# Two-layer attention and expert kernel: attention keys stacked during the first experts, the two samples run one behind the other, and the second sample's queries placed by six transfers through DRAM

## The chip, the cores and the metric

The kernel runs on 8 cores of one Trainium2 chip. Each core has five engines with queues of their own: TensorE (PE, with its weight loads PEld), VectorE (DVE), ScalarE (ACT), GpSimd (POOL) and SyncE (SP), which here issues every transfer. The 16 samples of the batch are shared out, two to a core, and the cores don't talk to each other. The metric is the device time in microseconds of the slowest core.

## What is computed

```python
x = x + L0_xattn(ctx, ctx, layernorm(x), ssm_kernel, D)   # causal convolution of outer products k*v, read by q
x = x + L0_ffn(layernorm(x), ...)                          # 16 experts, top 2 weighed by a sigmoid, and 2 shared ones
x = x + L1_xattn(layernorm(x), ctx, mask, mask, Wq, bq, Wk, bk, Wv, bv)
x = x + L1_ffn(layernorm(x), W_fc, W_proj)                 # ternary weights, squared relu, rms norm

def L1_xattn(target, source, ...):                         # 16 heads of 8 channels, 256 positions
    q = Wq @ target + bq; k = Wk @ source + bk; v = Wv @ source + bv
    dot = mask * (q . k / sqrt(8)) - (1 - mask) * 1e6
    return (softmax(dot) * mask) . v
```

A sample of x is 128 channels (partitions) by 256 positions. Results are kept close to float32: float32 matmuls run as products of a high and a low part, and attention scores as bf16 products of queries and keys split in three parts each.

## The kernel before

The program is raw: each engine runs a list of instructions written out by hand and waits on semaphores. A core holds two samples, b = 0 and 1. The stages that the change touches:

**Experts.** `product` (its matmuls are at L1186) makes the gate and up products of expert j for both samples; ACT applies the gelu (L640), DVE makes the hidden row y (`hidden`, L864), PE the output (`second`, L1224), and DVE adds the weighed output to x (`weigh`, L874). The loop over j = 2..17 runs first(j+2), then second(j). For the experts in HELPED, ACT and POOL weigh and add sample 1 in a separate tile, which DVE adds at the end (`add_helped`). SP loads weights into a ring of 7 (`weights_load`, issued once second(j-7) is done), ACT makes the rounded high part (L585), POOL the low part (L486). Beside the experts DVE works off 28 steps that prepare the ternary weights of the last layer (`ternary`: magnitude L926, total L928, mean L930, limit L933, above L935), laid out by expert in three tables, from expert 6 to expert 16; POOL then scales them (L552, four instructions on 128x1024), and two "sign" and two "signed" steps follow in the attention.

**Keys.** PE makes the keys of both samples in one matmul, ACT adds the bias (L616), POOL multiplies by the mask (L516) during the first expert. ACT and POOL split them in three bf16 parts at experts 6 to 13. After the last weight load and the mask rows (23 small transfers), SP writes the parts to DRAM (`spill`, L319, three transfers of 128 KB) and reads them back into kz, 48 rows for the even and 48 for the odd heads (`stack`, L328, six transfers, 768 KB in all).

**Queries.** After the experts come the statistics and norm of both samples (L961 to L349), the query projection (L1263), and the split in three parts by DVE (L978, L982, L985) and ACT (L687, L690). PE places them by selection matmuls (`place_pairs`, L1278, three for each of 8 pairs and each sample), ACT copies each pair to qs (`stack_pair`, L695).

**Scores.** Pass one finds each row's maximum: 32 matmuls `maxima(g)` (L1293, 16 for each sample), each reduced by DVE (L989); POOL splits the negated maxima, PE turns them, ACT copies them into qs. Pass two, `scores2(i)` (L1318), makes the 32 score tiles for ACT's exponentials (L714), and `gather` (L1340) multiplies by the values. PE's order is 14 maxima, and then for each i: maxima(14+i), scores2(i), a gather or a turn. Three banks hold maxima, so maxima(g) waits for reduction g-3. Then `fold` divides and adds to x, sample 0 and then 1, norm 3 follows, and the last layer.

`keep_warm` fills PE's wait with idle matmuls (L1076, L1077).

## Time and profile before

| | us |
|---|---|
| median of 3 runs (lowest, highest) | 159.62 (158.69, 160.25) |
| the profiled execution | 159.29 |
| its slowest core, 3: first to last instruction | 157.5 |
| spans of the 8 cores | 154.1 to 157.5 |

Busy shares on core 3: PE 86%, DVE 69%, ACT 61%, POOL 46%. A row of the profile is one group of instructions: start and duration in microseconds, engine, line, operation, result <- operands with their sizes, how many, and in brackets the idle time ahead of it with what ended it. Core 3's times are used unless another core is named. TensorE's granted clock is 1.00 at 2.4 GHz and 0.50 at 1.2 GHz.

### The profile page before, as it was taken

The page shows a single profiled execution, that of the slowest core. Times are in us where ns is not written, and L with a number is a line of the kernel's source. Part 1 is how long each engine was busy: PE and PEld are TensorE (multiplying, and loading weights), DVE is VectorE, ACT ScalarE, POOL GpSimd, SP SyncE. Part 2 cuts the span into 40 slices and gives each one's busy share as a digit, 9 for nine tenths or more (in the row PEclk, how much of TensorE's full clock was granted, in tenths as well). Part 3 has the DMA queues.
Part 4 walks back from the last instruction along what each step waited for, and adds up shares of the span by engine and source line. Part 5 has one row for each costly group of instructions (what it writes and reads, how often), then busy time and mean ns, then how long its engine had stood idle before and what let it go on. Part 6 is the DMA issues. An engine that isn't in the chain of part 4 may idle for free.

```text
span 157.5 us, 3836 instructions; the slowest of 8 cores (154.1 to 157.5 us)
## 1 busy us (share of the span) xinstructions
PE 134.8 (86%) x1054; PEld 99.2 (63%) x1054; DVE 108.9 (69%) x234; ACT 96.7 (61%) x190; POOL 73.2 (46%) x120
## 2 busy tenths in 40 slices
PE   5999999787999999999771746997999997899771
PEld 4776775586988999999551334753344332778661
DVE  3826455638454699999996624799677986965962
ACT  5774972379565999653003240368978999856850
POOL 3055169779564799995069200234222410101740
PEclk9999999999999999999997585599999999999998
DMA  3999978920543655601413110000000000000001
GB/s 120 223 303 315 319 264 297 341 79 4 173 126 100 192 178 149 189 3 44 111 23 69 69 54 2 0 4 0 0 6 2 0 4 2 4 0 0 0 2 67
DMA packets 6377, 15.12 MB, mean 96 GB/s; under 512 B 742, under 2 KB 2037, under 8 KB 6005
## 3 DMA queue, kind: packets, MB, share of 16 engines
q1 hardware_dynamic: 6357, 14.88, 31.1%
q8 instruction: 9, 0.15, 0.4%
q14 instruction: 11, 0.09, 0.2%
HBM read 14.21 MB, written 0.67 MB: 94 GB/s over the span
## 4 chain that ended last, share of the span: by engine, by line
PE 58%; DMA 10%; SPq 8%; ACT 8%; issue 7%; DVE 6%; DVEq 1%; ACTq 0%
PE bank L1186 12%; DMA kz<-att_k_dram 7%; PE bank L1293 6%; PE bank L1224 6%; PE bank L1318 4%; PE bank L1097 4%; PE bank L1340 4%; PE bank L1278 3%; SPq L428 3%; PE bank L1076 2%; DMA att_k_dram<-kpart 2%; PE bank L1095 2%; PE bank L1077 2%; ACT work L714 2%; SPq L328 2%
## 5 line engine op out<-in xcount | busy, mean ns | idle before, releaser
L486 POOL TENSOR_TENSOR w_low<-w_raw,w_high 128x512 fp32r<-128x512 f32 x18 | 23.6, 1314 | 11.6 <-ACT w_high L585 11.6
L989 DVE TENSOR_REDUCE mx<-bank 128x2 f32<-128x512 f32 x32 | 21.1, 687 | 10.0 <-PE bank L1293 9.7
L1186 PE MATMUL bank<-x_high,w_high 128*128 128x256 f32 x72 | 23.1, 321 | 1.0 <-DVE y L864 1.0
L1186 PE MATMUL bank<-x_high,w_low 128*128 128x256 f32 x72 | 20.4, 284 | 0.0
L1186 PE MATMUL bank<-x_low,w_high 128*128 128x256 f32 x72 | 20.3, 283 | 0.0
L1224 PE MATMUL bank<-w_raw,y 128*128 128x256 f32 x72 | 18.5, 381 | 0.8 <-DVE y L864 0.5
L714 ACT ACTIVATE work<-bank 128x512 f32<-128x512 f32 x32 | 17.3, 601 | 2.1 <-PE bank L1318 1.5
L1076 PE MATMUL bank<-warm 128*128 128x256 bf16 x63 | 16.2, 297 | 1.6 <-DVE warm L765 1.6
L1293 PE MATMUL bank<-kz,qs 128*128 128x512 bf16 x32 | 13.4, 436 | 3.5 <-DMA kz<-att_k_dram 3.5
L1077 PE MATMUL bank<-warm 128*128 128x256 bf16 x63 | 16.2, 296 | 0.0
L1186 PEld LDWEIGHTS bank<-x_high,w_high 128*128 128x128 f32 x72 | 13.7, 191 | 1.9 <-issue 1.5
L1224 PEld LDWEIGHTS bank<-w_raw,y 128*128 128x128 f32 x72 | 12.4, 190 | 2.6 <-issue 1.6
L1186 PEld LDWEIGHTS bank<-x_low,w_high 128*128 128x128 f32 x72 | 13.7, 191 | 0.3
L558 POOL TENSOR_SCALAR mpt<-mx 128x8 bf16<-128x8 f32 x8 | 2.3, 286 | 24.8 <-DVE mx L989 24.8
L1186 PEld LDWEIGHTS bank<-x_high,w_low 128*128 128x128 f32 x72 | 13.7, 190 | 0.0
L640 ACT ACTIVATE gl<-bank,small 128x256 f32<-128x256 f32 x18 | 8.5, 474 | 8.0 <-PE bank L1186 6.0
L1318 PE MATMUL bank<-qs,kz 128*128 128x256 bf16 x64 | 11.8, 274 | 1.4 <-ACT work L714 1.2
L864 DVE SCALAR_TENSOR_TENSOR y<-bank,small,gl 128x256 f32<-128x256 f32 x18 | 8.5, 478 | 5.6 <-PE bank L1186 5.2
L585 ACT CAST w_high<-w_raw 128x512 fp32r<-128x512 f32 x18 | 10.9, 614 | 0.5 <-DMA w_raw<-in_experts 0.5
L695 ACT CAST qs<-bank 96x256 bf16<-96x256 f32 x16 | 5.4, 372 | 9.3 <-PE bank L1278 9.3
L874 DVE SCALAR_TENSOR_TENSOR x_all<-bank,cw,x_all 128x256 f32<-128x256 f32 x22 | 9.9, 476 | 1.5 <-PE bank L1224 1.5
L552 POOL TENSOR_TENSOR front<-front,t_scale 128x1024 bf16<-128x1024 bf16 x4 | 7.5, 1906 | 7.1 <-DVE front L935 7.1
(193 smaller groups left out, 317.9 us busy)
## 6 DMA issues: line engine op xcount, KB each, us to landing
w_raw<-in_experts SPq DMA_DIRECT2D x18, 384.0 KB, 3.4
front<-in_toeplitz SPq DMA_DIRECT2D x8, 256.0 KB, 6.4
front<-in_w_fc SPq DMA_DIRECT2D x1, 1024.0 KB, 4.8
front<-in_w_proj SPq DMA_DIRECT2D x1, 1024.0 KB, 8.4
pick_q<-in_pick_q SPq DMA_DIRECT2D x1, 576.0 KB, 10.3
att_k_dram<-kpart SPq DMA_DIRECT2D x3, 128.0 KB, 2.7
kz<-att_k_dram SPq DMA_DIRECT2D x2, 192.0 KB
ctx_t<-in_ctx_t SPq DMA_DIRECT2D x1, 256.0 KB, 3.3
```

Of the source, the lines that this page charges most:

```text
L486: nc.gpsimd.tensor_tensor(w_low[:, s, :], w_raw[:, j % WR, 0:WU], w_high[:, s, :].bitcast(F32), ALU.subtract).then_inc(w_low_ok, 1)
L585: nc.scalar.copy(w_high[:, j % WS, :], w_raw[:, j % WR, 0:WU]).then_inc(w_high_ok, 1)
L640: nc.scalar.activation(gl[:, j % 2, :], bank[:, j % 2, 0:T], ACT.Gelu, bias=bcol[:, 0, expert(j):expert(j) + 1]).then_inc(gl_ok, 1)
L714: nc.scalar.activation(probs[:, g % (2 * RING), :], bank[:, 3 + g % 3, :], ACT.Exp).then_inc(probed, 1)
L874: nc.vector.scalar_tensor_tensor(out=x_all[:, b, :], in0=bank[:, out_bank(j), L * b:L * b + L], scalar=cw[:, b, CT + expert(j):CT + expert ...
L989: nc.vector.tensor_reduce(mx[:, u, i % KB, :, i // KB], bank[:, g % 3, :].rearrange("p (e s) -> p e s", e=2), AX_X, ALU.max).then_inc(redu ...
L1076: nc.tensor.matmul(bank[:, at, 0:2 * P], warm[:, 0:P], warm[:, :], start=True, stop=True)
L1077: nc.tensor.matmul(bank[:, at, 2 * P:4 * P], warm[:, 0:P], warm[:, :], start=True, stop=True)
L1186: mm = nc.tensor.matmul(o, w[:, j % WS, c], xs[:, k, :], start=(k == 0 and n == 0), stop=(k == KB - 1 and n == 2))
L1224: mm = nc.tensor.matmul(o, y[:, j % 3, P * b:P * b + P], w_raw[:, j % WR, WU:WE], start=(j != 1 and (b == 0 or j in HELPED)), stop=(j >= S ...
L1293: nc.tensor.matmul(bank[:, g % 3, :], qs[:, n, L * b + P * k:L * b + P * k + P], kz[:, :, UNIT_PAIR[n], L * b:L * b + L], start=True, stop ...
L1318: mm = nc.tensor.matmul(bank[:, 3 + g % 3, L * k:L * k + L], kz[:, e, UNIT_PAIR[n], L * b + P * k:L * b + P * k + P], qs[:, n, L * b:L * b ...
```

## The change

- Keys: DVE adds bias and mask in one instruction ahead of the first expert; ACT and POOL split them there. SP spills them ahead of weight load 7 and stacks them around loads 7 to 9. The parts lie in DRAM in reversed order, so that a transfer's source is one run of 24, 16 or 8 rows where it was 3 or 2 blocks of 8. The mask rows go between later weight loads; their POOL steps are split up.
- Experts: the ternary steps run from expert 4 to 14 (same 28 steps), "signed" ahead of fold(0). HELPED takes experts 14 and 15 too. Expert 17's output for sample 1 gets a bank of its own, and a semaphore of its own for sample 0.
- Sample 0 is weighed, normed, projected and split (now all by DVE) first; then sample 1's helped sum, statistics and norm. ACT loads the Sqrt table after its last gelu and the Exp table after both roots, ahead of the pair copies.
- PE places the pairs of sample 0 alone, four ahead of the first maxima and four between them. It projects sample 1 after maxima(2); DVE splits it between its first three reductions; SP writes the three parts to DRAM (64 KB each) and reads them into qs by six transfers (384 KB), for which maxima(16) and scores2(16) wait (`q2_in`).
- Last stage: ACT keeps two ternary tiles ahead of the high part of sample 0 and one behind root 1; PE turns the ternary tiles ahead of the norm of sample 0.

The three ternary tables are left out of the diff, as are declarations.

```diff
-SLOTS_K = (0, 0, 0, 1, 1, 2)
+SLOTS_K = (2, 1, 0, 1, 0, 0)
...
-HELPED = tuple(range(4, 14))
+HELPED = tuple(range(4, 16))
...
+ADDS += [(NE - 2, 0), (NE - 1, 0), (NE - 2, 1), (NE - 1, 1), ("helped", 1)]
...
-PLACED_FIRST = 5
-STACKS = B * PAIRS
+PLACED_FIRST = 4
...
+PLACES = {2 * i - 6: i for i in range(PLACED_FIRST, STACKS)}
...
-            q.dma_start(dram[n].rearrange("c a l -> a c l"), parts[:, n, :]).then_inc(spilled, DMA)
-    def stack(q, dram, stacked):
...
-        for e in range(2):
-            for at, n in RUNS:
-                step = SLOTS_K[at + 1] - SLOTS_K[at] if n > 1 else 0
-                start = dram[SLOTS_K[at], 0, PAIRS * e]
-                src = bass.AP(start.tensor, start.offset, [[step * HD * H * BL, n], [H * BL, HD], [1, PAIRS * BL]])
-                q.dma_start(kz[SR * e + HD * at:SR * e + HD * (at + n), e], src).then_inc(stacked, DMA)
...
+    def stack(q, dram, e, stacked):
+        for slot, n in RUNS:
+            start = dram[2 - SLOTS_K[slot], 0, PAIRS * e]
+            src = bass.AP(start.tensor, start.offset, [[H * BL, HD * n], [1, PAIRS * BL]])
+            at = SR * e + HD * slot
+            q.dma_start(kz[at:at + HD * n, e], src).then_inc(stacked, DMA)
...
-            for j in range(WR, NE):
-                weights_load(j)
-            sp.wait_ge(aug_step, AUG_STEPS)
-            for t, slots in enumerate((SLOTS_Q, SLOTS_K)):
+            sp.wait_ge(k_parts, 1)
+            spill(sp, kpart, att_k_dram, k_spilled)
+            sp.wait_ge(k_spilled, SPILLED)
+            sp.wait_ge(kz_clear, 2)
+            stack(sp, att_k_dram, 0, k_stacked)
+            weights_load(WR)
+            weights_load(WR + 1)
+            stack(sp, att_k_dram, 1, k_stacked)
+            weights_load(WR + 2)
...
+            sp.wait_ge(aug_step, AUG_STEPS)
+            mask_out(0, SLOTS_Q)
+            weights_load(WR + 3)
+            mask_out(1, SLOTS_K)
             sp.dma_start(aug_dram[:, 1, 0], aug[:, 1, 0, :]).then_inc(aug_out, DMA)
-            sp.wait_ge(kz_clear, 2)
+            weights_load(WR + 4)
+            weights_load(WR + 5)
...
+                weights_load(WR + 6 + b)
...
-            sp.wait_ge(k_parts, 1)
-            spill(sp, kpart, att_k_dram, k_spilled)
-            sp.wait_ge(k_spilled, SPILLED)
-            stack(sp, att_k_dram, k_stacked)
+            for j in range(WR + 8, NE):
+                weights_load(j)
+            for part, ready in enumerate((q_high, q_mid, q_parts)):
+                sp.wait_ge(ready, 2)
+                sp.dma_start(att_q_dram[part].rearrange("c a l -> a c l"), qpart[:, part, L:BL]).then_inc(q_spilled, DMA)
+            sp.wait_ge(q_spilled, SPILLED)
+            for slot, n in RUNS:
+                for e in range(2):
+                    start = att_q_dram[SLOTS_Q[slot], 0, PAIRS * e]
+                    src = bass.AP(start.tensor, start.offset, [[H * L, HD * n], [L, PAIRS], [1, L]])
+                    at = SR * e + HD * slot
+                    sp.dma_start(qs[at:at + HD * n, :, L:BL], src).then_inc(q2_in, DMA)
...
-            for j in range(1, WS):
-                weights_low(j)
+            weights_low(1)
+            weights_low(2)
+            pool.wait_ge(d_added, 1)
+            pool.wait_ge(k_high, 1)
+            nc.gpsimd.tensor_tensor(rest[:, 1, :], qkf[:, :], kpart[:, 0, :], ALU.subtract).then_inc(k_rest, 1)
...
-            pool.wait_ge(mask_in, DMA)
-            pool.wait_ge(k_biased, 1)
-            nc.gpsimd.tensor_tensor(qkf[:, :], qkf[:, :], mask_all[:, :], ALU.mult).then_inc(kf_ok, 1)
+            pool.wait_ge(k_mid, 1)
+            pool.wait_ge(k_rest, 1)
+            nc.gpsimd.tensor_tensor(kpart[:, 2, :], rest[:, 1, :], kpart[:, 1, :], ALU.subtract).then_inc(k_parts, 1)
+            weights_low(3)
...
+            for n in range(PARTS):
+                mask_part(0, n)
...
+                if j - WS < PARTS:
+                    mask_part(1, j - WS)
...
-            act.wait_ge(kv_done, 1)
-            nc.scalar.activation(qkf[:, :], bank[:, KEY_BANK, :], ACT.Identity, bias=bqk[:, 1:2]).then_inc(k_biased, 1)
-            for b in range(B):
-                norm_root(act, 1, b)
+            act.wait_ge(kf_ok, 1)
+            nc.scalar.copy(kpart[:, 0, :], qkf[:, :]).then_inc(k_high, 1)
...
+            norm_root(act, 1, 0)
+            act.wait_ge(k_rest, 1)
+            nc.scalar.copy(kpart[:, 1, :], rest[:, 1, :]).then_inc(k_mid, 1)
+            norm_root(act, 1, 1)
...
-                if j == 6:
-                    act.wait_ge(kf_ok, 1)
-                    nc.scalar.copy(kpart[:, 0, :], qkf[:, :]).then_inc(k_high, 1)
-                if j == 8:
-                    act.wait_ge(k_rest, 1)
-                    nc.scalar.copy(kpart[:, 1, :], rest[:, 1, :]).then_inc(k_mid, 1)
+                if j + 3 == NE:
+                    act.wait_ge(table_ok, 2)
+                    nc.scalar.activation(table[:, :], epsc[:, :], ACT.Sqrt).then_inc(table_ok, 1)
...
-            for b in range(B):
-                act.wait_ge(qf_ok, b + 1)
-                nc.scalar.copy(qpart[:, 0, L * b:L * b + L], qkf[:, L * b:L * b + L]).then_inc(q_high, 1)
-            for b in range(B):
-                act.wait_ge(q_rest, b + 1)
-                nc.scalar.copy(qpart[:, 1, L * b:L * b + L], rest[:, 0, L * b:L * b + L]).then_inc(q_mid, 1)
...
+                units = slice(c, PAIRS, PAIRS // UH) if b else slice(UH * c, UH * c + UH)
...
+                stack_pair(n)
+            maxima(0)
...
+            ternary_kept(0)
+            ternary_kept(1)
             split_high(0)
-            for n in range(4):
-                ternary_kept(n)
+            ternary_kept(2)
             norm_root(act, 3, 1)
+            ternary_kept(3)
             split_high(1)
...
+            dve.wait_ge(kv_done, 1)
+            dve.wait_ge(mask_in, DMA)
+            nc.vector.scalar_tensor_tensor(out=qkf[:, :], in0=bank[:, KEY_BANK, :], scalar=bqk[:, 1:2], in1=mask_all[:, :],
+                                           op0=ALU.add, op1=ALU.mult).then_inc(kf_ok, 1)
...
+            def weigh(j, b):
+                dve.wait_ge(used if b or j < NE - 1 else last_used, j + 1 if b or j < NE - 1 else 1)
...
-            for j in range(SH, NE):
...
+            for j in range(SH, NE - 2):
+                hidden(j + 2)
...
+                for b in range(1 if j in HELPED else B):
+                    weigh(j, b)
...
-                if j == HELPED_AFTER:
-                    add_helped()
...
-            for b in range(B):
-                dve.wait_ge(weighed, ADDS.index((NE - 1, b)) + 1)
-                nc.vector.bn_stats(stat6[:, 2, b, :], x_all[:, b, :]).then_inc(stat_ok, 1)
-            for b in range(B):
-                dve.wait_ge(stat_ok, 2 * B + b + 1)
-                nc.vector.bn_aggr(mv[:, 2, b, :], stat6[:, 2, b, :]).then_inc(mean_ok, 1)
...
-            for b in range(B):
-                norm_apply(dve, 2, b)
-            dve.wait_ge(wq_scaled, 2)
...
+            weigh(NE - 2, 0)
+            weigh(NE - 1, 0)
+            dve.wait_ge(weighed, ADDS.index((NE - 1, 0)) + 1)
+            norm_stats(2, 0)
+            norm_mean(dve, 2, 0)
+            weigh(NE - 2, 1)
+            norm_apply(dve, 2, 0)
+            weigh(NE - 1, 1)
...
+                elif step == 1:
+                    dve.wait_ge(qf_ok, b + 1)
+                    nc.vector.tensor_copy(qpart[:, 0, cols], qkf[:, cols]).then_inc(q_high, 1)
...
+                elif step == 3:
+                    dve.wait_ge(q_rest, b + 1)
+                    nc.vector.tensor_copy(qpart[:, 1, cols], rest[:, 0, cols]).then_inc(q_mid, 1)
...
+            dve.wait_ge(wq_scaled, 2)
+            for step in range(QUERY_STEPS):
+                query(0, step)
+            add_helped()
+            dve.wait_ge(weighed, len(ADDS))
+            norm_stats(2, 1)
+            norm_mean(dve, 2, 1)
+            norm_apply(dve, 2, 1)
+            for g in range(NS):
+                reduce_maxima(g)
+                for step in range(2 * g, min(2 * g + 2, QUERY_STEPS)):
+                    query(1, step)
...
+            for m in range(2):
+                ternary("signed", m)
...
-            for m in range(2):
-                ternary("signed", m)
...
+                if j == NE - 1:
+                    outputs_read(pe, j - 2)
...
+                    if j == NE - 1 and b == 0:
+                        mm.then_inc(last_used, 1)
...
-            keep_warm(14, 0)
+            keep_warm(8, 0)
...
-            for b in range(B):
...
+            project(0)
+            keep_warm(7, 0)
...
+                if b:
+                    pe.wait_ge(q2_in, STACKED)
+                else:
+                    pe.wait_ge(q_stacked, n + 1)
...
-                    pe.wait_ge(q_stacked, 2 * PAIRS)
+                    pe.wait_ge(q_stacked, PAIRS)
+                if g == H:
+                    pe.wait_ge(q2_in, STACKED)
...
+                if g == QUERY_AFTER:
+                    project(1)
...
-            turn(3, 0, xt4_turned, 7)
             for n in range(4):
                 turn_ternary(n)
+            turn(3, 0, xt4_turned, 7)
```

## Rows read from the trace of the kernel before

**Rows 1.** Cores: span, granted clock.

```profile
core 0: 154.2 us, clock 0.960
...
core 2: 156.5 us, clock 0.971
core 3: 157.5 us, clock 0.953
```

**Rows 2.** The chain that ended last, core 3: start, us, what.

```profile
76.79 3.76 DMA att_k_dram<-kpart
...
84.14 11.34 DMA kz<-att_k_dram
```

**Rows 3.** Timeline of PE, core 0.

```profile
92.45 1.49 PE L1293 MATMUL bank<-kz,qs 128*128 128x512 bf16 x3
```

**Rows 4.** Timeline, core 3, last expert to first maxima.

```profile
77.50 1.10 PE L1224 MATMUL bank<-w_raw,y 128*128 128x256 f32 x4 [0.53 <-DVE y L864]
...
80.17 7.50 POOL L552 TENSOR_TENSOR front<-front,t_scale 128x1024 bf16<-128x1024 bf16 x4 [7.07 <-DVE front L935]
...
80.61 4.03 SPq L328 DMA_DIRECT2D kz<-att_k_dram  x6
...
82.42 1.28 ACT L343 ACT_TABLE_LOAD   x1 [7.82 <-DVE mv L964]
...
84.38 1.54 DVE L349 TENSOR_SCALAR xn<-x_all,mv,rstd 128x256 f32<-128x256 f32 x1
...
86.07 1.19 PE L1263 MATMUL bank<-xn,small 128*128 128x256 f32 x2 [4.41 <-DVE xn L349]
...
95.82 1.44 PE L1293 MATMUL bank<-kz,qs 128*128 128x512 bf16 x3 [3.46 <-DMA kz<-att_k_dram]
```

**Rows 5.** Timeline, core 3, start of the experts.

```profile
35.15 1.28 POOL L516 TENSOR_TENSOR qkf<-qkf,mask_all 128x512 f32<-128x512 f32 x1 [0.27 <-POOL aug L509]
35.21 1.31 DVE L897 TENSOR_TENSOR pick<-countf,best_atf 128x64 f32<-128x64 f32 x1
...
37.05 0.36 PE L1186 MATMUL bank<-x_high,w_high 128*128 128x256 f32 x1 [0.95 <-DVE y L864]
```

**Rows 6.** Costly groups, core 3: busy, mean ns | idle before.

```profile
L989 DVE TENSOR_REDUCE mx<-bank 128x2 f32<-128x512 f32 x32 | 21.1, 687 | 10.0 <-PE bank L1293 9.7
```

**Rows 7.** Transfers issued: count, KB each, us to landing.

```profile
att_k_dram<-kpart SPq DMA_DIRECT2D x3, 128.0 KB, 2.7
```

**Rows 8.** Timeline of PE and ACT, core 3, exponentials' start.

```profile
107.84 0.38 PE L1293 MATMUL bank<-kz,qs 128*128 128x512 bf16 x1
...
107.23 1.28 ACT L714 ACT_TABLE_LOAD   x1 [0.60 <-PE bank L1318]
...
114.53 0.60 ACT L714 ACTIVATE work<-bank 128x512 f32<-128x512 f32 x1 [0.51 <-PE bank L1318]
```

**Rows 9.** Timeline of DVE and ACT, core 3, last reduction to norm 3.

```profile
122.14 0.69 DVE L989 TENSOR_REDUCE mx<-bank 128x2 f32<-128x512 f32 x1 [0.17 <-PE bank L1293]
...
129.98 0.18 DVE L1034 BATCH_NORM_AGGREGATE mv<-stat_last 128x2 f32<-128x6 f32 x1
130.50 1.23 DVE L940 TENSOR_TENSOR front<-front 128x2048 uint16<-128x2048 uint16 x1 [0.34 <-issue]
...
132.08 1.28 ACT L343 ACT_TABLE_LOAD   x1
...
134.04 0.41 DVE L349 TENSOR_SCALAR xn<-x_all,mv,rstd 128x256 f32<-128x256 f32 x1
```

**Rows 10.** Windows, core 3: us, PE, PEld, DVE, ACT, POOL busy, granted clock, DMA.

```profile
85.00:91.40 6.40, 4.22 (x13) 2.57 (x14) 4.71 (x9) 1.54 (x4) 2.67 (x2) 0.50 0.23 74
...
95.00:101.60 6.60, 5.78 (x21) 3.79 (x22) 3.96 (x6) 1.47 (x4) 1.06 (x5) 0.50 0.00 0
```

**Rows 11.** Window, core 3, no engine: granted clock, DMA share, GB/s.

```profile
89.00:95.00 6.00, 0.78 0.12 49
```

**Rows 12.** Timeline of DVE, core 2.

```profile
85.22 1.54 DVE L349 TENSOR_SCALAR xn<-x_all,mv,rstd 128x256 f32<-128x256 f32 x1
```

177 lines of the change are left out of this document (83 added, 94 removed).

## The prediction

> **What bounds the kernel now.** I read the cores first. Spans differ by 3.4 us: core 0 takes 154.2, core 3 157.5 [rows 1]. Then the chain of core 3, which sets the time: between the experts and the attention it holds two transfers, the keys' spill (3.76 us after its last issue) and their stacking (11.34 us after its last issue) [rows 2]. The timeline shows what waits: PE is idle 3.46 us ahead of the first maxima at 95.82 [rows 4]. On core 0 the first maxima start at 92.45, held by the queries alone [rows 3]. From there to the end it is 61.7 us on both cores (154.2 - 92.45, 157.5 - 95.82), though their clocks differ. So the keys cost the slowest core 3.4 us at most. What would come next is the path of the queries: experts' end (PE, 77.50), norm (the Sqrt table load at 82.42, 1.28 us; xn at 84.38), projection (86.07), split, placing [rows 4]. Later, PE and ACT bound the second pass, and a chain over ACT and DVE the norm and the last layer.
>
> The profiled execution took 159.29 us, 1.8 more than core 3's span, and 0.2% less than the median of 159.62. I sum against 157.5, in core 3's times.
>
> **Start of the experts.** DVE takes the keys' bias and mask on itself, about 0.7 us like its other 512-element instructions [rows 6], while it would wait for the convolution's last sums: nothing. POOL's mask product at 35.15 goes. With it may go what it does to DVE: the 128x64 comparison at 35.21 lasted 1.31 us, to the end of the POOL instruction, and y behind it left PE idle 0.95 us [rows 5]. Against that, the third key part (about 1.2 us on POOL) now runs near the norm of sample 1, which may end 0.3 later. I take -0.5 (bounds -0.95 and +1.0, the latter if the norm waits a whole such instruction).
>
> SP: the spill is issued near 30, lands near 36, six stack transfers are out by about 43. Loads 7 and 8 were issued at about 40, so they lie between; load 10 slips about 0.7 behind six mask transfers. A weight has over 3 us between landing and PE's use. I put nothing on the path; cover gone, it would be up to 0.7.
>
> **End of the experts to the first maxima.** The ternary steps fill DVE until expert 14 instead of 16. By the sum of their durations (16 us, and 8 us of hidden and weigh instructions, from 51.2) DVE is through at about 75.4, and the last two outputs no longer wait as at 77.50 (0.53) [rows 4]. Sample 0 is weighed by about 77.4, its statistics are out at 78.2, the root needs no table load, and xn can start at about 78.9 against 84.38.
>
> But POOL's four scalings follow the ternary steps: 7.50 us in all, 1.9 each [rows 4]. They now run at about 76.5 to 84. The xn at 84.38 lasted 1.54 us beside them, one without them 0.41 [rows 4, 9]; it ended with a POOL instruction. So xn ends at about 80.4. The projection takes 0.7 at full clock, step 0 of the split 0.5, to 81.7. The copies and subtractions that follow each wait for POOL's instruction if they contend like xn or the comparison: done at about 85.1. Without that, four steps of 0.41 and their semaphores are done at 83.9.
>
> The Trainium skill, SBUF — State Buffer, section "Who interferes with whom", says that a DVE instruction in a two-port mode or with two SBUF inputs, and a GpSimd instruction that reads SBUF, hold the shared port in turn for their whole length. Both lengths above, 1.54 and 1.31, agree [rows 4, 5]; by the rule the split ends at 85.1, without it at 83.9.
>
> Then, ahead of ACT's first pair copy: helped sum 0.42, statistics and mean of sample 1 0.8, root 0.3, Exp table load 1.28, its instruction 0.2, the copy 0.37, with semaphores 3.6 us. This load stood at 107.23 before the first exponential [rows 8]; now the pair copies are queued behind it. First maxima: 85.1 + 3.6 = 88.7 against 95.82, 7.1 earlier (87.5 without contention).
>
> **To the second sample.** PE at half clock: maxima 0 and 1, a placing, maxima 2, the projection at 1.19 [rows 4]: 3.1 us. DVE then has step 0 (0.5), a copy (0.45), reduction 1 (0.69 [rows 6]), two steps (0.9), reduction 2, the last step (0.45): 3.6. The third spill lands 2.7 after issue [rows 7], six issues take 4.03 as for the keys [rows 4], and the last lands 2.7 after its issue, so 0.7 of issue and landing overlap: 3.1 + 3.6 + 2.7 + 4.03 + 2.7 - 0.7 = 15.5 after the first maxima, at 104.2. The 14 maxima ahead of it are through at about 102, since DVE does one in 0.69. So PE waits about 2 us for `q2_in`, a new wait, and behind it in PE's queue stands scores2(2): ACT and DVE run dry too.
>
> The landing has two ends. From below it is the spill's 2.7. From above it is the keys' 11.34. In the keys' last 6 us the transfers used 0.12 of 16 engines, two of them, at 49 GB/s [rows 11]: few engines carried long shares. The queries are half as many bytes, so on two engines 5.7. I take 2.7, since the sources are now runs of 24, 16 and 8 rows and not 3 or 2 blocks.
>
> The Trainium skill, DMA: Bandwidth & Descriptors, section on why a DMA increments its semaphore by 16, says that the slowest dimension of both sides sets how many engines take part, the largest number up to 16 that divides it on both. The share of 0.12, two engines, agrees for blocks of 2 [rows 11]; by it the new transfers get 12, 16 and 8, and the landing is near the spill's, without it up to 5.7.
>
> From maxima(16) at 107.84 to the ninth exponential at 114.53 it was 6.7 us, 1.28 of it the table load [rows 8]; now 5.4: 104.2 + 5.4 = 109.6, 4.9 earlier. The rest of the second pass keeps its pace, so its last exponential comes 4.9 earlier.
>
> **Clock.** Around the start of the attention core 3 was at half clock for 6.4 and 6.6 us [rows 10], with idle stretches ahead. After the change PE is idle about 3 us while ACT loads its table, mostly idle between maxima, and idle again at `q2_in`. If the half clock reaches into the second pass, each microsecond there costs about half. Bounds 0 and 3.3 (one stretch of 6.6); I take 0.5.
>
> **Tail.** After the last reduction (122.83) DVE did two sign steps and fold(0), whose mean was out at 130.16; ACT took it at 132.08, after the exponentials. "Signed" now stands ahead of the fold: 2.7 us (1.23 each, and gaps). The mean comes at 132.9, 0.8 after ACT is free; with a semaphore +0.9 (bounds 0 and 2.7) [rows 9]. Its table load, the root, and the second sample's columns wait for it. ACT's and PE's new order in the last layer stays under the second fold: nothing.
>
> **Slowest core.** With the keys gone it is another: core 2's xn starts at 85.22, 0.8 behind core 3's [rows 4, 12]. +0.8.
>
> Sum: 157.5 - 4.9 (which holds the -0.5) + 0.5 + 0.9 + 0.8 = 154.8, plus 1.8: **156.6 us**.
>
> **Rivals.**
> - Queries in time and full clock: DVE isn't held by POOL (-1.2), the landing or the issues are shorter (-1.5), no clock loss (-0.5). 153.4. For it speaks that the issue of 4.03 was measured on transfers of twice the bytes; against it the xn of 1.54. 0.20.
> - The change doesn't do what it says: the wait moves but the attention starts as on core 0. The keys' 3.4 go and the rest is eaten by `q2_in` and the tail: 154.2 + 0.8 + 1.8 = 156.8. It can't be told from mine by the time; its chance is in mine, 0.50 together.
> - The landing takes 5.7, two engines, as the last keys did: +3.0, 159.6, no change. 0.18.
> - Slower: the landing keeps the keys' 11.34. Row length falls from 8 KB to 512 bytes, so the number of pieces grows, and if that and not bytes sets the price, it is +8.6: 165.2. It decides from a landing 2.7 + 2.7 = 5.4 us after the last issue on, where the gain of 2.7 is spent. Against it: the keys' rate, 49 GB/s on two engines, is that of bytes. 0.07.
> - Half clock holds for a stretch of the second pass and signed costs its full 2.7: 156.6 + 2.8 + 1.8 = 161.2, slower by 1.2%. 0.05.
>
> **How the numbers follow.** A change within 1% (158.0 to 161.2 on 159.62) is about what can't be told from none. Mine is 0.50, its own range 155.0 to 158.2, from the bounds of clock, start and tail; a tenth of it lies above 158.0. Faster: 0.45 + 0.20 = 0.65; same: 0.05 + 0.18 = 0.23; slower 0.12. The range takes in mine, the first rival and the landing of 5.7, 0.88 together, and leaves out the two slower cases: 153.0 to 160.0.
>
> **What would show it.** Right: no wait for kz; first maxima near 88.7; a wait of PE for qs<-att_q_dram near maxima(16), 2 us; no table load before the first exponential and one ahead of the pair copies; xn of sample 0 lengthened by POOL; an idle ACT ahead of norm 3 of about 0.9; cores within 1.5 us of one another. Wrong: `q2_in` in before maxima(15), or over 4 us late; half clock in the second pass; PE waiting for weights 7 to 12; or the last outputs still waiting for DVE, if the ternary steps run past expert 14.

## Result and the profile after the change

The changed kernel takes 158.19 us (median of 4 runs, 157.20 to 160.30) against 159.94 for the kernel before on the same chip. The ratio is 0.9899, 95% interval 0.9851 to 0.9947: 1.0% faster. Forecast was 156.6, 1.9% faster. Runs over 1.5% above the fastest of their kernel, as that of 160.30, count as slow and are left out of every ratio here, but not of the medians. The profiled execution took 158.34 us, 1.7 us above its slowest core (1.8 before), which is now core 2.

The cores of the changed kernel: span, granted clock.

```profile
core 1: 153.3 us, clock 0.973
core 2: 156.6 us, clock 0.959
core 3: 155.9 us, clock 0.959
```

The cores are not within 1.5 us of one another; they spread over 3.3 us, almost as before [rows 1], though no core waits for `kz`. I read core 3 again, since the forecast is written in its times. First comes the start of the experts, where [rows 5] stood.

Timeline of core 3: start, us, engine, line, operation.

```profile
29.52 1.15 POOL L547 TENSOR_TENSOR kpart<-rest,kpart 128x512 bf16<-128x512 f32 x1 [0.27 <-POOL aug L543]
29.81 1.01 DVE L354 TENSOR_SCALAR xn<-x_all,mv,rstd 128x256 f32<-128x256 f32 x1
...
33.43 0.28 PE L1228 MATMUL bank<-x_high,w_high 128*128 128x256 f32 x1
```

The norm of sample 1 takes 1.01 us, where it took 0.41 in the kernel before; it lies beside GpSimd's third key part and ends 0.15 behind it (30.82 against 30.67). The first product starts 0.8 later than before on this core. (The comparison of [rows 5] is no longer held, and the first output comes 0.90 sooner behind the first product on all cores.)

Who waits in the experts, on core 2, the slowest: us in all, times, longest.

```profile
ACT w_high L613 <- DMA w_raw<-in_experts: 8.9, 7, 1.8
```

Weights come late, which the forecast had put at nothing. And on that core's chain of waits stands one of them, beside VectorE's comparisons:

```profile
58.61 5.06 DMA w_raw<-in_experts
...
76.64 0.68 DVE front L963
77.63 0.82 DVE front L963
```

Then the stretch of [rows 4], core 3, from the last comparisons to the first maxima, by engine (DVE, ACT, POOL, PE):

```profile
70.74 1.65 DVE L963 TENSOR_TENSOR front<-front,t_limit 128x512 bf16<-128x512 bf16 x1
...
77.81 0.68 DVE L963 TENSOR_TENSOR front<-front,t_limit 128x512 bf16<-128x512 bf16 x1
...
82.68 0.65 DVE L354 TENSOR_SCALAR xn<-x_all,mv,rstd 128x256 f32<-128x256 f32 x1
...
85.34 1.93 DVE L1007 TENSOR_TENSOR rest<-qkf,qpart 128x256 f32<-128x256 f32 x1
...
89.75 1.28 ACT L712 ACT_TABLE_LOAD   x1
...
91.16 1.16 ACT L717 CAST qs<-bank 96x256 bf16<-96x256 f32 x4
...
79.44 7.55 POOL L580 TENSOR_TENSOR front<-front,t_scale 128x1024 bf16<-128x1024 bf16 x4
...
78.04 1.10 PE L1268 MATMUL bank<-w_raw,y 128*128 128x256 f32 x4 [0.41 <-DVE x_all L902]
...
91.65 0.86 PE L1348 MATMUL bank<-kz,qs 128*128 128x512 bf16 x2 [2.70 <-ACT qs L717]
```

VectorE's last comparison ends at 78.49, not 75.4. The last outputs still wait for VectorE (0.41). GpSimd scales from 79.44 to 87.0; the first subtraction of the split takes 1.93 us and ends at 87.27, 0.3 behind the last of these four instructions. The pair copies stand behind the Exp table load, and the first maxima start at 91.65: 4.2 earlier than [rows 4], 2.95 later than forecast.

The second sample's queries, core 3: SP's issues, PE's `maxima(16)`, then windows with length, granted clock, DMA share and GB/s.

```profile
95.49 2.78 SPq L469 DMA_DIRECT2D att_q_dram<-qpart  x3
99.75 2.73 SPq L476 DMA_DIRECT2D qs<-att_q_dram  x6
```

```profile
105.01 0.38 PE L1348 MATMUL bank<-kz,qs 128*128 128x512 bf16 x1
```

```profile
103.80:104.00 0.20, 1.00 0.07 10
104.00:104.20 0.20, 1.00 0.00 0
```

The six issues take 2.73 us and not 4.03, and all has landed by 104.0, some 2 us behind the last issue and 1.0 ahead of `maxima(16)`. PE never waits for `q2_in`.

The end, core 3: ScalarE, PE, then two windows with the busy time of PE, PEld, DVE, ACT, POOL, granted clock, DMA.

```profile
128.98 1.28 ACT L348 ACT_TABLE_LOAD   x1 [0.75 <-DVE mv L1078]
```

```profile
137.51 0.41 PE L1195 MATMUL bank<-ident,xn 128*128 128x128 f32 x2 [2.11 <-DVE xn L354]
```

```profile
146.00:150.00 4.00, 2.49 (x18) 1.97 (x16) 3.53 (x6) 2.44 (x7) 1.95 (x3) 0.98 0.00 0
150.00:152.00 2.00, 2.00 (x11) 2.00 (x11) 0.00 (x0) 0.26 (x1) 0.00 (x0) 0.50 0.00 0
```

ScalarE waits 0.75 for fold(0)'s mean, as forecast; before the change it came to its table load straight from the exponentials [rows 9]. New is that PE stands idle 2.11 us ahead of the second turn, and that the last outputs run at half clock (0.50). In the kernel before core 3 was at full clock up to 156, behind its last output at 154.2.

### The profile page after: what moved, and what is told of

It reads as the page before. It is cut to its first block, busy times and chain, and to the rows that moved or that the text cites. A ratio compares the mean times of both kernels' runs of the same rounds, so it can differ in the third digit from the quotient of the medians.

```text
span 156.6 us, 3775 instructions; the slowest of 8 cores (153.3 to 156.6 us)
## 1 busy us (share of the span) xinstructions
PE 133.1 (85%) x1032; PEld 97.0 (62%) x1032; DVE 109.1 (70%) x237; ACT 92.9 (59%) x181; POOL 75.3 (48%) x121
## 4 chain that ended last, share of the span: by engine, by line
PE 42%; DVE 21%; issue 13%; ACT 8%; DMA 5%; POOL 4%; SPq 4%; DVEq 1%; ACTq 0%; POOLq 0%
PE bank L1348 7%; DMA w_raw<-in_experts 5%; PE bank L1228 4%; PE bank L1139 4%; PE bank L1268 4%; PE bank L1118 3%; POOL w_low L515 2%; PE bank L1119 2%; PE bank L1377 2%; PE bank L1137 2%; PE bank L1399 2%; SPq L458 2%; DVE front L963 2%; DVE y L1092 2%; DVE rest L1007 2%
## 5 line engine op out<-in xcount | busy, mean ns | idle before, releaser
L515 POOL TENSOR_TENSOR w_low<-w_raw,w_high 128x512 fp32r<-128x512 f32 x18 | 23.0, 1284 | 15.8 <-ACT w_high L613 15.0
L1018 DVE TENSOR_REDUCE mx<-bank 128x2 f32<-128x512 f32 x32 | 20.5, 685 | 4.4 <-PE bank L1348 4.0
L1118 PE MATMUL bank<-warm 128*128 128x256 bf16 x64 | 17.0, 302 | 1.6 <-DVE warm L786 1.6
L1119 PE MATMUL bank<-warm 128*128 128x256 bf16 x64 | 16.9, 302 | 0.0
L348 ACT ACTIVATE rstd<-mv,epsc 128x1 f32<-128x1 f32 x8 | 2.4, 295 | 15.8 <-DVE mv L344 13.8
L562 POOL TENSOR_TENSOR x_helped<-x_helped,scaled_out 128x256 f32<-128x256 f32 x11 | 9.6, 876 | 3.1 <-ACT scaled_out L689 3.1
L816 DVE TENSOR_TENSOR work<-bank,work 128x512 f32<-128x512 f32 x8 | 5.3, 689 | 7.5 <-ACT work L631 3.8
```

Source lines behind the costliest of these rows:

```text
L515: nc.gpsimd.tensor_tensor(w_low[:, s, :], w_raw[:, j % WR, 0:WU], w_high[:, s, :].bitcast(F32), ALU.subtract).then_inc(w_low_ok, 1)
L562: ins = nc.gpsimd.tensor_tensor(x_helped[:, :], x_helped[:, :], scaled_out[:, n % 2, :], ALU.add)
L1018: nc.vector.tensor_reduce(mx[:, u, i % KB, :, i // KB], bank[:, g % 3, :].rearrange("p (e s) -> p e s", e=2), AX_X, ALU.max).then_inc(redu ...
L1118: nc.tensor.matmul(bank[:, at, 0:2 * P], warm[:, 0:P], warm[:, :], start=True, stop=True)
L1119: nc.tensor.matmul(bank[:, at, 2 * P:4 * P], warm[:, 0:P], warm[:, :], start=True, stop=True)
```

## The stages of every kernel

All experiments are read by the same eight distances. Each is the mean over 8 cores of the time between two instructions on the timelines: start of the first product; from it to the end of the last output; to the norm of sample 0; to the first maxima; to the ninth exponential; to the last; to the norm of sample 1 ahead of the last layer; to the end.

| kernel | first product | last output | norm | first maxima | 9th exp | last exp | 2nd norm | end | slowest span | ratio to before (95%) |
|---|---|---|---|---|---|---|---|---|---|---|
| before | 32.61 | 45.95 | 5.78 | 9.74 | 18.66 | 16.94 | 8.59 | 17.48 | 157.5 | 1 |
| changed | 33.47 | 46.68 | 2.16 | 8.82 | 18.72 | 17.33 | 9.17 | 18.76 | 156.6 | 0.990 (0.985-0.995) |
| masks_late | 33.28 | 46.60 | 2.16 | 9.01 | 17.95 | 17.41 | 9.08 | 18.52 | 155.6 | 0.989 (0.985-0.993) |
| keys_late | 32.99 | 46.92 | 2.16 | 9.09 | 18.71 | 17.41 | 9.08 | 18.71 | 156.9 | 0.990 (0.985-0.995) |
| both_late | 33.32 | 46.03 | 2.16 | 8.96 | 17.68 | 17.41 | 9.08 | 18.58 | 154.8 | 0.985 (0.977-0.992) |
| fewer | 33.71 | 44.68 | 1.81 | 10.35 | 18.54 | 17.37 | 9.47 | 18.70 | 156.4 | (one run) |
| pairs_first | 33.34 | 47.05 | 2.16 | 6.36 | 18.54 | 17.45 | 9.04 | 18.89 | 154.0 | 0.982 (0.977-0.988) |
| scale_late | 33.40 | 46.81 | 2.16 | 7.13 | 20.77 | 17.30 | 9.21 | 18.55 | 156.5 | 1.003 (0.998-1.007) |
| scale_last | 33.76 | 46.90 | 2.16 | 7.35 | 18.42 | 17.37 | 9.12 | 18.88 | 154.7 | 0.981 (0.974-0.988) |
| ends_back | 32.73 | 47.28 | 2.16 | 8.80 | 18.61 | 16.94 | 8.59 | 18.04 | 155.4 | 0.982 (0.976-0.987) |
| warm_hole | 33.94 | 46.91 | 2.16 | 8.89 | 18.57 | 17.37 | 9.12 | 18.03 | 157.7 | 0.983 (0.977-0.989) |
| b_layout | 32.61 | 46.15 | 5.78 | 8.47 | 18.66 | 16.94 | 8.59 | 17.57 | 155.3 | 0.986 (0.982-0.990) |
| q_blocks | 33.66 | 47.18 | 2.16 | 8.83 | 18.70 | 17.37 | 9.12 | 18.92 | 157.0 | 0.988 (0.981-0.995) |
| best1 | 32.51 | 46.31 | 2.16 | 7.20 | 18.75 | 16.94 | 8.59 | 18.50 | 153.4 | 0.966 (0.960-0.971) |
| best2 | 32.83 | 45.28 | 2.16 | 4.71 | 18.78 | 16.94 | 8.68 | 18.24 | 148.6 | 0.947 (0.942-0.951) |
| best3 | 32.40 | 46.27 | 2.16 | 4.71 | 18.65 | 16.94 | 8.78 | 18.30 | 150.1 | 0.946 (0.942-0.950) |

How much of "first product" is chance: the changed kernel and nine others have the same computation up to it, and it still comes at 32.99 to 33.94, so differences below 1 us in this column are told by the instruction itself. In the profiled execution of warm_hole core 1 stands 1.7 us and more above the others; of it only the column "end" is used, core by core.

## Experiments

**1. Late weights: masks or keys?** All weight loads ahead of the mask transfers:

```diff
-            weights_load(WR + 2)
+            for j in range(WR + 2, NE):
+                weights_load(j)
...
-            weights_load(WR + 3)
```

> The changed kernel, with all 23 mask transfers behind the last weight load instead of between loads 10 to 15. Measure: the stretch from the first product to the end of the last output, 45.9 us on every core before, 45.6 to 47.8 after, where 0.9 is won at the start and 1.4 at the last outputs. Theory A (the mask rows make weights 13 to 15 late): the stretch falls to about 45.0 on every core, ScalarE's waits for w_raw (8.9 us in 7 on core 2) to under 2, and the program is 1.5 us faster than the changed kernel, 0.980 of before. Theory B (the keys' stacking makes the weights late, the masks nothing): the stretch stays at 46 to 48, program 0.990. Rival C (the mask rows now land too late): PE waits for them at the first maxima.

And the keys' spill and stacking behind all else instead (their lines ahead of load 7 are gone):

```diff
             for j in range(WR + 8, NE):
                 weights_load(j)
+            sp.wait_ge(k_parts, 1)
+            spill(sp, kpart, att_k_dram, k_spilled)
+            sp.wait_ge(k_spilled, SPILLED)
+            sp.wait_ge(kz_clear, 2)
+            stack(sp, att_k_dram, 0, k_stacked)
+            stack(sp, att_k_dram, 1, k_stacked)
```

> The changed kernel, with the keys' spill and stacking behind the last weight load and the mask rows, as before the change, but with the changed layout in DRAM (runs of 24, 16 and 8 rows). Theory A (masks make the weights late): the stretch of the experts stays near 46 to 47.5. Theory B (keys do): it falls to 45.0 to 45.3. In both: the spill is issued at about 70, the stacking near 75; if the new layout spreads over more engines, it lands within 4 us of its last issue instead of 11.34, kz is in by about 82, and the first maxima at about 91 wait for nothing: program as the changed kernel, 0.990, or 0.985 under B. If the landing stays at 11.34, kz is in near 90.

Neither theory got its 45.0. Each kernel loses one slip and keeps the other. In masks_late the steps of experts 12 to 14 are back at 2.30 us on most cores, but an earlier step (2.30 us elsewhere) takes up to 3.96 behind the keys' stacking. In keys_late that one is gone and the later ones stay (2.8 to 4.5 us). ScalarE's waits for w_raw on core 2 fall from 8.9 us in the changed kernel to 5.1 in masks_late, and then something else stands at the end; PE on core 2 of masks_late:

```profile
77.10 1.10 PE L1263 MATMUL bank<-w_raw,y 128*128 128x256 f32 x4 [0.97 <-DVE x_all L897]
78.49 1.10 PE L1263 MATMUL bank<-w_raw,y 128*128 128x256 f32 x4 [0.28 <-DVE x_all L897]
```

VectorE, with its ternary steps, takes what the weights give back. keys_late gives one thing more: its stacking, late but in the new layout, takes 2.65 us for its issues and has landed 4 to 5 us behind the last of them, not 11.34 [rows 2]. The windows (length, granted clock, DMA share, GB/s) show it done within 78:

```profile
70.32 2.65 SPq L333 DMA_DIRECT2D kz<-att_k_dram  x6
```

```profile
77.00:78.00 1.00, 1.00 0.11 16
78.00:79.00 1.00, 1.00 0.00 0
```

**2. Weights or VectorE?** Both moved back (both_late), and then four of VectorE's comparisons left out as well (fewer):

```diff
-    ... 13: ("above", 1, 0, 4), 14: ("above", 1, 2, 4),
-    ... 13: ("above", 1, 1, 4), 14: ("above", 1, 3, 4),
```

> The changed kernel with SP's order of before in the experts: all weight loads first, then the masks, then the keys' spill and stacking (changed layout). With the masks alone moved back, the steps of experts 12 to 14 kept their 2.30 us, yet the last output ended on average at 46.6 us after the first product, as in the changed kernel (46.7), because the last two outputs waited for VectorE. Theory D (VectorE's 24 ternary steps, lengthened beside GpSimd, bound the end of the experts, and late weights only take the same time earlier): no step before 13 is over 2.37 us and the stretch is still 45.8 to 46.8. Theory W (weights alone): 45.0 on every core. The first maxima may wait for kz up to 1 us, since spill and stacking start 9 us later than in the mask-free case.

> The kernel with the transfers in the order of before, and with VectorE's four comparisons of the second ternary matrix left out (0.68 to 1.65 us each, so that matrix is left wrong). Theory D (VectorE bounds the end): no output waits for VectorE, the stretch of the experts is 44.8 to 45.1 us on every core, 1.5 less than with them. Theory W, or a bound in PE's or ScalarE's own order: it stays as with the comparisons.

In both_late the weights are in time on seven cores, no step before the last three is over 2.5 us, and the stretch is still 45.4 to 46.2. Without the four comparisons it is 43.9 to 45.4. So VectorE bounds the end of the experts, at about 46.1 on seven cores, as theory D said, and late weights come on top: 0.65 us on average, 1.6 on the slowest core (47.8 against 46.2). The bound is not a fixed one: on core 3, the one core of both_late with a late weight (a step of 2.60), none of the last steps waited for VectorE, and its stretch was the shortest, 45.4. The program may have gained from both_late (0.985, an interval that overlaps the changed kernel's); 1.0 us of what its profile gained stands in the column of the ninth exponential, where PE's half clock happened to lie in the projection instead of in the maxima.

**3. Pair copies ahead of root and table load.**

```diff
-            for b in range(B):
-                norm_root(act, 2, b)
-            act.wait_ge(table_ok, 3)
-            nc.scalar.activation(table[:, :], epsc[:, :], ACT.Exp).then_inc(table_ok, 1)
+            norm_root(act, 2, 0)
...
+            for n in range(PLACED_FIRST):
+                stack_pair(n)
+            norm_root(act, 2, 1)
+            act.wait_ge(table_ok, 3)
+            nc.scalar.activation(table[:, :], epsc[:, :], ACT.Exp).then_inc(table_ok, 1)
```

> The changed kernel, with ScalarE's first four pair copies ahead of the root of sample 1 and of the Exp table load. In the changed kernel the placings of sample 0 stand ready from 88.2 (core 3), and the copies start at 91.16 behind root and table load. If that queue is what holds the first maxima: they start at about 89.0 to 89.4 on core 3 instead of 91.65, everything behind keeps its distance, the program is 2.3 us faster than the changed one, 0.975 of before. Rival: the norm of sample 1, now behind four copies, becomes late for its projection and q2_in for maxima(16), which had 1.0 us to spare: then the ninth exponential comes only 1 to 1.5 us earlier, 0.982.

From norm to first maxima 8.82 fell to 6.36 us and the 9th exponential kept its distance (18.54): 2.4 us kept, no wait for `q2_in`. ScalarE and PE, core 3:

```profile
89.38 1.19 ACT L714 CAST qs<-bank 96x256 bf16<-96x256 f32 x4 [6.40 <-PE bank L1329]
...
90.77 1.28 ACT L728 ACT_TABLE_LOAD   x1
```

```profile
89.89 0.59 PE L1350 MATMUL bank<-kz,qs 128*128 128x512 bf16 x2 [0.28 <-ACT qs L714]
```

By the ratios (0.982 against 0.990) the program is 1.2 us faster than the changed one, less than 2.4, with an experts' stretch 0.4 longer in the profiled execution. 0.982 is the rival's number, but not its mechanism; where the rest of the 2.4 went is open.

**4. GpSimd's scalings held back: all, or the last.**

```diff
             pool.wait_ge(t_step, T_STEPS - 4)
+            pool.wait_ge(xn_ok, 3 * B)      # scale_late: ahead of all four
...
+                    if m and half:
+                        pool.wait_ge(xn_ok, 3 * B)      # scale_last
```

> The changed kernel, with GpSimd's four scalings (7.55 us from 79.44 on core 3) held back until both norms are out, so that they lie beside the first reductions. If they lengthened xn (0.65 against 0.41) and the first subtraction of the split (1.93 against 0.42): both return to 0.41 and 0.42, first maxima 1.7 us earlier, program 0.979 of before. Rival: they now lengthen the subtractions of sample 1's split (0.42 each at 95.94 and 97.26) by up to 1.9 each, the queries' transfers get late, PE waits for q2_in at maxima(16): program between 0.985 and 0.993.

> The changed kernel, with only the last of GpSimd's four scalings held until both norms are out. It is the fourth, 85.1 to 87.0 on core 3, that lies beside the first subtraction of the split (1.93 us against 0.42 alone). Expected: that subtraction 0.42, first maxima 1.5 us after less time than now (8.8 us from xn of sample 0 falls to 7.3), and since the scaling is done by 91 to 92 it touches none of the second sample's steps: ninth exponential 1.5 us earlier too, 0.981 of before. With all four held back the second sample's split paid what the first one won. Rival: the same happens here, 0.990.

scale_late won 1.7 us ahead of the first maxima and paid 2.05 behind them. The second sample's split paid, as the rival said, but not by the rival's way: no PE wait for `q2_in` appears; VectorE's lengthened steps stand ahead of its own reductions. The ratio of 1.003 is above the rival's range too: the profiled execution (158.3 us) was the fastest of ten, and what the others lost beside these stages was not traced. Core 3:

```profile
94.21 1.14 DVE L1005 CAST qpart<-qkf 128x256 bf16<-128x256 f32 x1
...
95.87 1.51 DVE L1008 TENSOR_TENSOR rest<-qkf,qpart 128x256 f32<-128x256 f32 x1
...
89.60 7.50 POOL L581 TENSOR_TENSOR front<-front,t_scale 128x1024 bf16<-128x1024 bf16 x4 [9.46 <-DVE xn L354]
```

scale_last won 1.47 and kept it; the first subtraction is short there, core 3:

```profile
85.59 0.42 DVE L1009 TENSOR_TENSOR rest<-qkf,qpart 128x256 f32<-128x256 f32 x1
```

**5. Both ends.** In ends_back the third key part goes ahead of the mask steps, and the last layer has the order of before (ScalarE's too, not shown). warm_hole is the changed kernel with more idle matmuls between the two turns, and nothing else:

```diff
+            nc.gpsimd.tensor_tensor(kpart[:, 2, :], rest[:, 1, :], kpart[:, 1, :], ALU.subtract)
             pool.wait_ge(mrow_in, DMA)
...
             fold(0, 1)
+            for m in range(2):
+                ternary("signed", m)
...
+            turn(3, 0, xt4_turned, 7)
             for n in range(4):
                 turn_ternary(n)
-            turn(3, 0, xt4_turned, 7)
-            keep_warm(16, 6)      # warm_hole alone
+            keep_warm(26, 6)      # warm_hole alone
```

> The changed kernel with two small parts undone. (1) GpSimd makes the third key part ahead of the mask steps, at about 28.1 to 29.3, so it no longer lies beside xn of sample 1 at 29.8: xn returns from 1.01 to 0.41 and the first product starts 0.6 earlier. (2) The order of the last layer of before: the two signed steps behind fold(0), the ternary tiles turned behind the norm of sample 0. Last exponential to xn of sample 0 falls from 3.3 to 2.6 us. Together 1.3 us if nothing takes their place: 0.982 of before. Rival for (2): the half clock at the end (0.5 from 149.9 on) comes from PE's idle 2.1 us ahead of the second turn, which this order fills with the ternary tiles: then the stretch from xn of sample 1 to the end falls too, from 18.9 to 17.5 on most cores, 0.974. If the half clock comes from the low load of the last layer itself, it stays at 18.9.

> The changed kernel with 26 instead of 16 pairs of idle matmuls between the two turns of the last stage, which fills PE's idle 2.1 us there. Theory H (that hole is what brings the half clock at about 150): no half clock before the last 2 us, the stretch from xn of sample 1 to the end falls from 18.9 to 17.5, program 1.4 us faster than the changed one, 0.981. Theory L (the last layer's own load, PE busy 0.62 to 0.8 there): it still falls at about 150, program 0.990.

In ends_back GpSimd's key part (27.73, 1.15) is over before the norm, and the norm takes 0.41; the second half gives exactly before's 16.94 and 8.59:

```profile
27.73 1.15 POOL L542 TENSOR_TENSOR kpart<-rest,kpart 128x512 bf16<-128x512 f32 x1 [0.91 <-ACT kpart L648]
...
29.10 0.41 DVE L354 TENSOR_SCALAR xn<-x_all,mv,rstd 128x256 f32<-128x256 f32 x1
```

The last stage fell from 18.76 to 18.04 us there (17.7 to 17.9 on six cores, one 18.3, one 19.2), and to 18.03 with more idle matmuls in warm_hole (six cores 17.75 to 17.9, the others 18.2 and 19.3). In the changed kernel only core 1 had 17.8, the others 18.3 to 19.4. So on average filling the hole gives back 0.7 of the slow-down of 1.28 us (18.76 - 17.48), which fits theory H. The rest is of two kinds: even the cores that kept the full clock to their last output take 17.8, 0.3 more than before, and in each of the two runs two cores still dropped early.

That the hole decides it is not shown. best1 and best2 below have the order of before and no such hole; yet their last stage takes 18.50 and 18.24, and in best1 four cores ran it in 19.1 to 19.4 at half clock from 145.0 to 147.0 on, 3 us and more ahead of their last output. In the kernels with the hole the average lies between 18.5 and 18.9. So the hole makes the half clock there more frequent at most, and what else decides it stays open.

**6. The layout alone, in the kernel before.**

```diff
-SLOTS_K = (0, 0, 0, 1, 1, 2)
+SLOTS_K = (2, 1, 0, 1, 0, 0)
...
-            q.dma_start(dram[n].rearrange("c a l -> a c l"), parts[:, n, :]).then_inc(spilled, DMA)
+            q.dma_start(dram[2 - n].rearrange("c a l -> a c l"), parts[:, n, :]).then_inc(spilled, DMA)
...
-                src = bass.AP(..., [[step * HD * H * BL, n], [H * BL, HD], [1, PAIRS * BL]])
+                src = bass.AP(..., [[H * BL, HD * n], [1, PAIRS * BL]])
```

> The kernel before, with one part of the change alone: the keys' parts lie reversed in DRAM, so that a stacking transfer reads one run of 24, 16 or 8 rows instead of 3 or 2 blocks of 8. Order, place and number of all transfers as before. With this layout the keys landed 4.5 us after their last issue where they were stacked late in the changed kernel, against 11.34. If so here: kz is in at about 89.1 instead of 95.5 on core 3, no PE waits for it at the first maxima, all cores start them 12.75 us ahead of their first exponential as core 0 does, spans 154.2 to 155.3, program 2.0 to 3.4 us faster, 0.980 to 0.987. That would be as much as the whole change gives. Rival: the old length was contention or the place of the transfers, not their shape: kz still comes at 95, ratio 1.00.

It came as the first theory said: 0.986, within the intervals as much as the whole change (0.990). Same order, same bytes; SP's issues, and the windows of the DMA, core 3:

```profile
80.45 2.87 SPq L328 DMA_DIRECT2D kz<-att_k_dram  x6
```

```profile
85.00:86.00 1.00, 1.00 0.77 147
86.00:87.00 1.00, 0.72 0.50 98
87.00:88.00 1.00, 0.50 0.26 41
88.00:89.00 1.00, 0.50 0.00 0
```

The share is 0.26 to 0.77 until the end, where it was 0.12 over the last 6 us [rows 11], the keys are in at 88 and not at 95.5, and all cores take 8.47 us from norm to first maxima, as core 0 did. The Trainium skill, DMA: Bandwidth & Descriptors, section "Why a DMA increments its semaphore by 16 and not by 1", lets the slowest dimension decide how many engines take part; the shares agree, 3 and 2 blocks before, 24 and 16 rows now.

The layout changed one thing more: the old blocks of a transfer were the same 8 rows, read two or three times. The packets of the two traces on core 3 speak against that as the cause. Each has 96 packets of 8 KB for the keys. In the last 6 us of the kernel before one took 0.31 us, and 1.7 were under way on average; in b_layout one took 0.71, with 8.4 under way. The old packets were not slow, they were few at a time. Beside them each transfer leaves packets of 4 bytes, 26 in all in the kernel before and 72 in b_layout; by the rule just named the engines of the six transfers add up to 2 x (3 + 2 + 8) = 26 and 2 x (12 + 16 + 8) = 72.

The same asked of the queries:

> The changed kernel, with the queries' six transfers described by blocks of 8 rows (3, 3, 2, 2, 1, 1 blocks) as the outermost dimension of their source, the same addresses in the same order. In the changed kernel the last of them landed 2 us after its issue (104.0 on core 3), 1.0 ahead of maxima(16). If the outermost dimension of the source decides how much of the transfer hardware takes part: landing 5 to 6 us after the last issue, PE waits 2.5 to 3.5 us for q2_in at maxima(16), the ninth exponential comes 2 to 3 us later, program 1.005 to 1.01 of before. If it doesn't: no wait, 0.990.

Nothing changed. This tells less than hoped: its blocks of 8 rows follow one another without a gap, so that blocks and rows describe one even run, and its six transfers left the same 72 packets of 4 bytes as those of the changed kernel. It shows only that writing a run as blocks costs nothing here, and does not test how the number of blocks acts on the queries.

**7. Put together.** best1 has both_late's queue (with the keys' spill ahead of the masks), experiment 3's pair copies, experiment 5's orders, and the last scaling held back:

> A version put together from what the runs showed: the changed kernel with weight loads undisturbed (keys' spill, mask rows and keys' stacking behind them, in this order), the third key part ahead of the mask steps, four pair copies ahead of root 1 and the Exp table load, the fourth scaling held back, and the last layer's order of before. By the stages, against the changed kernel: start -0.7, experts -0.65 on average and -1.6 on the slowest core, pair copies -2.4, subtraction -1.5, last exponential to second norm -0.6, half clock at the end -0.7: spans near 148.5 to 150, program 0.945 to 0.955 of before. Rivals: the keys land after 87 and hold the first maxima (then the gain of the pair copies and of the subtraction is lost in part, 0.965); the queries of sample 2 come late for maxima(16).

0.966, short of the 0.955. Core 0 took the expected 4.9 us from norm to first maxima, the others 6.4 to 7.7. VectorE and GpSimd of best1, core 0 and then core 1:

```profile
80.22 0.53 DVE L354 TENSOR_SCALAR xn<-x_all,mv,rstd 128x256 f32<-128x256 f32 x1
...
76.85 5.65 POOL L577 TENSOR_TENSOR front<-front,t_scale 128x1024 bf16<-128x1024 bf16 x3
```

```profile
82.11 2.11 DVE L354 TENSOR_SCALAR xn<-x_all,mv,rstd 128x256 f32<-128x256 f32 x1
...
78.47 5.60 POOL L577 TENSOR_TENSOR front<-front,t_scale 128x1024 bf16<-128x1024 bf16 x3
```

On core 0 the norm starts 0.4 us ahead of the end of the second scaling (80.60) and ends 0.15 behind it; on core 1 it starts 0.1 ahead of the end of the second (82.22), and ends 0.15 behind the end of the third. One instruction costs 0.1 or 1.7 us by its phase.

That is not the whole difference. Core 4 took 6.4 us at full clock, which is core 0's 4.9 and a long norm; the six cores with 7.7 ran their placings at half clock besides (core 1 from 85.6 to 89.0), for 1.3 us more. The last stage, 18.50, missed its expected gain too (experiment 5).

So the scalings were spread to where VectorE has nothing on the path:

```diff
             pool.wait_ge(t_step, T_STEPS - 4)
+            scale_ternary(0, 0)
+            pool.wait_ge(xn_ok, 3 * B)
+            scale_ternary(0, 1)
             for u in range(NQ):
...
+            scale_ternary(1, 0)
+            scale_ternary(1, 1)
```

> The put-together version with the scalings spread: one at once, one behind both norms, two behind the last negated maxima (near 119, ahead of the signed steps at 127). In the version before, the norm of sample 0 took 0.53 us on core 0, where it fell between two scalings, and 2.11 us on core 1, where it fell into one; from that norm to the first maxima it was 4.9 us on core 0 and 7.2 to 7.7 on the others. If GpSimd's scalings are the whole of that: 4.9 to 5.2 on every core, first sign of them elsewhere none, cores 2.3 us closer to core 0, program 0.950 to 0.958 of before. Rival 1: ScalarE's root of sample 1, now behind four copies, is the other part of the 2.7 (it waited 2.15 us on core 1 against 0.85 on core 0): 6.0 to 6.5. Rival 2: the two late scalings lengthen fold(0)'s steps: last exponential to second norm grows from 8.6 to over 9.5.

4.70 or 4.71 us on every core, and no half clock ahead of the first maxima on any: both went with the scalings, and ScalarE's root was no part. 0.947, 151.3 us (6 runs); spans 146.6 to 148.6. The norm on core 3:

```profile
80.30 0.41 DVE L354 TENSOR_SCALAR xn<-x_all,mv,rstd 128x256 f32<-128x256 f32 x1
```

```diff
+                else:
+                    keep_warm(2, 7)      # best3, behind the last outputs
```

> The same with two pairs of idle matmuls behind each output of the last layer from the fourth on, where PE waits 0.5 us for VectorE's w_low each time. If the load of the last layer decides its clock: no half clock ahead of the last 2 us, second norm to end 17.5 to 17.8 us on every core (18.5 on average in the put-together version, 19.1 to 19.4 on four cores), program 0.7 us faster than the version without. Rival: the idle matmuls stand ahead of the next output in PE's queue and lengthen its chain by up to 0.1 each: 17.9 to 18.2 on all, no change.

The rival's number, but not its mechanism: the full clock holds to the last output on every core and seven cores take 18.2 us, where the cores of best2 that kept it take 17.8. The outputs are not held: they stand 1.2 us apart with and without the idle matmuls. It is the sums behind them (L1469, here L1471) that start later, 0.12 us behind the last of these outputs without and 0.56 with, since four idle matmuls stand ahead of them. The program made no difference. Core 3 of best2 and of best3:

```profile
142.32 0.28 PE L1469 MATMUL bank<-one,acc 128*128 128x1 f32 x2
```

```profile
143.01 0.28 PE L1471 MATMUL bank<-one,acc 128*128 128x1 f32 x2
```

## Why the prediction was wrong

The direction, the first maxima as the point that decides, and `kz` in time were right; the size was not, 3.0 us forecast against 1.6. Its steps in core 3's times, forecast and trace:

| step | forecast | trace | difference |
|---|---|---|---|
| norm of sample 0 starts | 78.9 | 82.68 | +3.8 |
| from it to the first maxima | 9.8 | 8.97 | -0.8 |
| to the ninth exponential | 20.9 | 18.78 | -2.1 |
| to the second norm of the last layer | 26.4 | 26.5 | +0.1 |
| to the end, half clock included | 18.0 | 18.9 | +1.0 |

**The step that failed** is "DVE is through at about 75.4". It was 78.49, and GpSimd's scalings (79.44 instead of 76.5), the split (88.2 instead of 85.1) and the first maxima (91.65 instead of 88.7) all stand later by the same 3 us. The sum had 24 us of work from 51.2 and no idle time. VectorE's windows (length, busy time, granted clock, DMA share, GB/s), from its first ternary step on, on core 3 of the changed kernel and then on core 2 of both_late, where the weights are in time:

```profile
57.00:63.00 6.00, 4.58 (x12) 1.00 0.82 199
63.00:69.00 6.00, 4.20 (x10) 1.00 0.54 146
...
sum 26.90, DVE 22.53; mean DVE 4.51
```

```profile
57.00:63.00 6.00, 5.00 (x10) 1.00 0.60 166
63.00:69.00 6.00, 5.90 (x12) 1.00 0.41 130
...
sum 26.00, DVE 24.19; mean DVE 4.84
```

The work was about right (22.5 and 24.2; the first less, since the same 24 ternary steps took 15.5 us there and 17.4 here). The idle time was not: 4.4 us on core 3, 3.2 of it from 57 to 69, the stretch behind late weights, and still 1.8 with the weights in time, 1.5 of it before 63, when the step list gave VectorE too little; from there on it was full to the end, and what it had not done earlier stood in the way of the last outputs. So two terms were set at nothing: VectorE's own idle time, and the late weights, which hold PE's outputs and with them VectorE's next steps. "A weight has over 3 us between landing and PE's use" held for loads that land in 3.4 us (median of core 3 before), not for loads that share the DMA and take 5.8 (median of core 2 after; 4.4 on core 3). The condition was named in the prediction (the ternary steps running past expert 14); it was given no term and no chance.

**Start of the experts**: both effects came, the comparison 0.9 sooner and the norm 0.6 later. Net -0.3 without the arrival of the inputs, forecast -0.5.

**Contention in the split** was sized right: from the end of the last scaling to the end of the split 1.2 us, forecast 1.1. The rule of the Trainium skill, SBUF — State Buffer, section "Who interferes with whom", that one of the two engines then waits for the other's whole instruction, agrees with it, and with the 2.11 and the 1.01 us of the norm, which each end 0.15 behind a GpSimd instruction. What was missed is that it is a matter of phase, and that the scalings needn't lie there.

**Landing of the queries**: forecast 2.7 and issues of 4.03, measured some 2 and 2.73, so the forecast wait of 2 us for `q2_in` is 1.0 us of room. This hid 2.1 us of the first error. This part of the first rival came true; its short split and its full clock did not. The two rivals with a long landing were wrong. For the keys the single runs are what shortened the landing (experiment 6); for the queries that is inferred, no run gave them another shape.

**Tail**: +0.9 forecast, +1.0 measured. **Clock**: 0.5 forecast for the second pass, which the half clock did not reach on core 3 (it ended at 102.1, ahead of `maxima(16)`). Instead the last stage took 1.3 more on average: about 0.3 of it also on core 1, which kept the full clock to its last output, and about 1.0 by the half clock. The hole ahead of the second turn, which the new order opened and which filled gives back 0.7, was not looked for. **Slowest core**: 0.8 forecast, 0.7 measured (156.6 against 155.9), for another reason: above all 0.7 us more of late weights. (161.2, the time of the last rival, is 1.0% above 159.62 and not 1.2%.)
